# Rows of x and of the output dealt to partitions one at a time in place of in pairs

### What is the reference?

```python
agg = segment_sum(edge_attr, dst, 6250)            # sum of the edge rows of each node
xn  = layernorm(x)
gnn = xn + leaky_relu(agg @ W1.T + b1) @ W2.T + b2
q, k, v = xn @ wq + bq, xn @ wk + bk, xn @ wv + bv   # 8 heads of 32
q, k = elu(q) + 1, elu(k) + 1
mix = (q @ (k.T @ v)) / (q @ sum(k) + 1e-6) @ wo + bo  # per head
x   = x + gnn + mix
# one routing for all tokens (from their mean): the same two experts for every token
y   = layernorm(x)
x   = x + layernorm(y + sum_i w_i * (gelu(y @ W1_i + b1_i) @ W2_i + b2_i)) 
```

### What was edited?

Partition p of tile t now holds node 125t + p: x is loaded and the output stored as 1 KB rows, two for each partition of a block (the rows of the two tiles lie 125 rows apart). aggT is then read in its own order: the two operations of stage 3 that read every other node are replaced by ones that read 250 nodes in a row. The tiles, their sizes, the waits and everything else are as they were.

```diff
-    xv = a["x"].rearrange("(b p t) d -> p b t d", p=TOK, t=2)
+    xv = a["x"].rearrange("(t p) d -> p t d", p=TOK)
...
-                sp.dma_start(x[:, bass.ds(2 * b, 2), :].rearrange("p t d -> p (t d)"),
-                             xv[:, bass.ds(b, 1), :, :].rearrange("p o t d -> p (o t d)")).then_inc(
+                sp.dma_start(x[:, bass.ds(2 * b, 2), :], xv[:, bass.ds(2 * b, 2), :]).then_inc(
                     first_x[b] if isinstance(b, int) and b < 4 else x_in[par], 16)
...
-    def by_tile(t):
-        return t.rearrange("p c (t n) -> p c t n", t=2)
-    def of_block(b):
-        return aggT[:, :, bass.ds(BLK * b + PAD, BLK)].rearrange("p c (n t) -> p c t n", t=2)
...
-                    act.activation(by_tile(ag[0][:, kp]), of_block(k + 1), ACT.Copy).then_inc(gh_ready, 1)
+                    act.activation(ag[0][:, kp], aggT[:, :, bass.ds(BLK * (k + 1) + PAD, BLK)], ACT.Copy)\
+                       .then_inc(gh_ready, 1)
...
-                    pool.tensor_tensor(by_tile(ag[1][:, kp]), of_block(k + 1), by_tile(ag[0][:, kp].bitcast(F32)),
-                                       ALU.subtract).then_inc(gl_ready, 1)
+                    pool.tensor_tensor(ag[1][:, kp], aggT[:, :, bass.ds(BLK * (k + 1) + PAD, BLK)],
+                                       ag[0][:, kp].bitcast(F32), ALU.subtract).then_inc(gl_ready, 1)
...
-    ov = out.rearrange("(b p t) d -> p b t d", p=TOK, t=2)
+    ov = out.rearrange("(t p) d -> p t d", p=TOK)
...
-                sp.dma_start(ov[:, bass.ds(k, 1), :, :].rearrange("p o t d -> p (o t d)"),
-                             o5[:, kp].rearrange("p t d -> p (t d)")).then_inc(out_done[kp], 16)
+                sp.dma_start(ov[:, bass.ds(2 * k, 2), :], o5[:, kp]).then_inc(out_done[kp], 16)
```

### Where does the old version spend its time?

One profiled execution on the slowest core, in us unless ns is written; L12 is line 12 of the kernel. 1 busy time (PEld: TensorE's weight loads), 2 busy tenths in 40 slices (PEclk: granted clock), 3 DMA queues, 4 the chain that ended last, 5 costly groups with the idle time before them and its releaser, 6 DMA issues. The chain is left out here.

```text
span 914.9 us, 21372 instructions
## 1 busy us (share of the span) xinstructions
PE 802.8 (88%) x6996; PEld 693.6 (76%) x6996; DVE 679.4 (74%) x1563; ACT 362.9 (40%) x795; POOL 444.0 (49%) x836
## 2 busy tenths in 40 slices
PE   1578889889989999999989777479999999999992
PEld 0356566666667888888889776379999999999992
DVE  4767777776567788888758999466877777877874
ACT  1132232322325444444455443164444444555550
POOL 5633332332016455455547666014666666666664
PEclk9799999999999999999999999779999999999997
DMA  8899899998789677667000000120000000000001
GB/s 234 270 296 279 252 284 273 261 279 276 265 311 372 241 254 261 238 237 273 24 1 1 0 0 0 39 77 1 23 23 22 21 19 21 19 21 22 22 24 45
DMA packets 67050, 127.72 MB, mean 140 GB/s; under 512 B 3188, under 2 KB 6876, under 8 KB 67014
## 3 DMA queue, kind: packets, MB, share of 16 engines
q1 hardware_dynamic: 64718, 125.18, 42.6%
q10 hardware_dynamic: 2296, 2.09, 0.8%
HBM read 120.85 MB, written 6.40 MB: 139 GB/s over the span
## 5 line engine op out<-in xcount | busy, mean ns | idle before, releaser
L183 PE MATMUL ps<-ring,oh 128*32 128x256 f32 x1664 | 114.6, 395 | 46.8 <-DMA ring<-in_edge 19.9
L243 POOL TENSOR_TENSOR nw<-ny 125x2 f32<-125x2 f32 x150 | 45.6, 304 | 187.8 <-DVE ny L233 180.0
L1162 ACT ACTIVATE g<-ps,eb 128x250 f32<-128x250 f32 x200 | 82.4, 464 | 131.8 <-PE ps L77 131.8
L75 PE MATMUL ps<-xs,e 128*128 128x250 f32 x400 | 116.1, 290 | 3.4 <-DVE e L1346 2.9
L77 PE MATMUL ps<-xs,e 128*128 128x250 f32 x400 | 113.8, 285 | 0.0
L75 PE MATMUL ps<-e,gs 128*125 128x256 f32 x400 | 112.6, 281 | 0.9 <-DVE z L1293 0.9
L76 PE MATMUL ps<-xs,e 128*128 128x250 f32 x400 | 113.3, 283 | 0.0
L183 PEld LDWEIGHTS ps<-ring,oh 128*32 128x32 f32 x1664 | 45.4, 111 | 89.3 <-issue 63.6
L77 PE MATMUL ps<-e,gs 128*125 128x256 f32 x400 | 112.3, 281 | 0.0
L76 PE MATMUL ps<-e,gs 128*125 128x256 f32 x400 | 112.2, 280 | 0.0
L1323 DVE TENSOR_TENSOR gs<-g,gs 128x500 fp32r<-128x500 f32 x100 | 69.4, 696 | 28.1 <-ACT gs L1168 26.8
(11 more groups left out here) (217 smaller groups left out, 2339.8 us busy)
## 6 DMA issues: line engine op xcount, KB each, us to landing
ring<-in_edge SPq DMA_DIRECT2D x104, 1024.0 KB, 8.5
x<-in_x SPq DMA_DIRECT2D x25, 250.0 KB
out_x<-o SPq DMA_DIRECT2D x25, 250.0 KB
raw<-in_w SPq DMA_DIRECT2D x4, 512.0 KB, 5.1
kf<-in_dst_t SPq DMA_DIRECT2D x1, 416.0 KB, 5.6
wraw<-in_wk ACTq DMA_DIRECT2D x1, 256.0 KB, 5.4
wraw<-in_wv ACTq DMA_DIRECT2D x1, 256.0 KB, 7.6
wraw<-in_wq ACTq DMA_DIRECT2D x1, 256.0 KB, 6.3
```

Of the source, the lines that this page charges most:

```text
L75: pe.matmul(out, ah, bh, start=first, stop=False)
L183: last = pe.matmul(psR[32 * g:32 * g + 32, h, :], oh1[:, par, 8 * h + 2 * g + j, :], ring[:, 2 * par + h, g, j * D:(j + 1) * D], start=(j ...
L243: pool.tensor_tensor(w, y, y, ALU.mult).then_inc(root_step, 1)
L1162: last = act.activation(g[:, j, i, :], psF[j][:, i, :], ACT.Gelu, bias=eb1[:, c // FC, c % FC:c % FC + 1])
```

### How long did it take before?

| | |
|---|---|
| median of 3 | 918.61 us (916.64 to 920.42) |
| profiled execution | 916.64 us, span 914.9 us, mean granted clock 0.972 |
| PE busy | 802.8 us (88%) |
| DVE busy | 679.4 us (74%) |
| ACT busy | 362.9 us (40%) |
| POOL busy | 444.0 us (49%) |
| DMA packets | 67,050, 127.72 MB, mean 140 GB/s |

### What was expected?

It took transfers on 16 DMA engines (91% busy) to bound the kernel up to about 220 us, and PE from 260 us. 918.6 + 2.3 (x loads) + 0.3 (last store) - 0.3 (aggT reads) = 921 us, between 917 and 927.

### What happened to the run time?

Change in run time: +0.59%.

The changed kernel takes 923.78 us (median of 20 executions, 919.17 to 928.09) against 918.08 us (20 executions, 915.12 to 923.05): the ratio is 1.0059, with a 95% interval of 1.0044 to 1.0075, so it is slower by 0.6%, 4.0 to 6.9 us. The forecast was 921 us, between 917 and 927, with 28% for slower by over 0.5%. The profiled execution of the changed kernel has a span of 926.7 us, some 5 us more than its median execution, so the two profiles show the differences larger than they usually are.

A forecast was written before the change was run, and what follows sets the result against it.

The forecast's parts named there:

- 3,125 x 12 ns / 16 = 2.3 us: Loads of x, stage 1: 3,125 packets each costing 12 ns more, spread over 16 DMA engines, nearly all reaching the end: 2.3 us.
- at most 0.5 us of it reaches the end: Stage 3's unstrided aggT reads: ScalarE's copies save 1.1 us in all, of which at most 0.5 us shortens the kernel.
- The output stores: Storing the output as 1 KB rows: costs nothing except for the last store, perhaps 0.3 us.
- The strongest way to the other side: x loads spread more evenly over 16 engines, DVE's 40.6 us of waits shrink a tenth: 914 us; faster by over 0.5%: 8%.

### Why was the prediction right in direction and range, and wrong in its terms?

**What happened.** The change made the kernel 5.7 us slower by the medians, 5.4 us by the ratio of 1.0059. It is the difference of two effects, each larger than forecast. Loading and storing in 1 KB rows, alone, made the kernel 7.0 us slower (926.8 against 919.8 us, ratio 1.0070, 1.0048 to 1.0092). Reading aggT without a stride, alone, made it 4.5 us faster by the medians (915.3 against 919.8 us, ratio 0.9960, 0.9941 to 0.9979); in the trace stage 3 took 86.0 us in place of 89.0 us. The two medians leave 2.5 us, less than was measured for both together; 7.0 us and the 3.1 us by which stage 3 got shorter leave 3.9 us, and the intervals allow either. That the time still fell into the range of 917 to 927 us is in part luck: the forecast had the cost of the loads 4.7 us too small and the gain in stage 3 2.8 us too small, and the two errors partly cancel.

**The main cause.** Stage 1 is bound by 5 of the 16 DMA engines, since each load of x has 125 partitions and lands from 5 engines only, which also carry their sixteenth of the edges. Before the change five engines finish an edge load 4 to 6 us after the other eleven (medians). With x's loads split into 112 and 13 partitions, and nothing else, the kernel before falls from 919.8 to 892.1 us. The 1 KB rows put all their additional packets on these five: 25 more per block for each, on top of 64 and 25. With the loads on 16 engines, the changed kernel takes 889.2 us, 3.0 us less than the old one so loaded; no cost of the rows is seen and stage 3's gain is left. There TensorE had become the limit (busy in 120.0 of 120 us), which could hide a cost; what speaks against that stands under what stays open.

**The step that failed: "3,125 x 12 ns / 16 = 2.3 us".** The prediction took the DMA share of 91% for 16 engines equally busy and divided by 16. Divided by the five engines, the same 12 ns a packet would be 7.5 us; the run with all edges in 1 KB rows, below, does not bear out that price, so the near match may be chance. The direction and the path were right (stage 1 is bound by transfers, and the cost passes to the end), the term was mis-sized: 7.0 us measured, with the 1 KB rows alone. The share hid it: in 14% of the time between 60 and 180 us only five to seven packets were under way, and never fewer than five.

**The step on the reads of aggT: "at most 0.5 us of it reaches the end".** With both of the changes the stage got 3.1 us shorter (89.0 to 85.9 us), and with the plain reads alone 3.0 us. The prediction compared GpSimd's strided operation (1,282 ns) with another line's plain one (1,300 ns) and saw no gain; the same operation without the stride took 1,166 ns. And it looked only at what TensorE waited for, not at VectorE's leaky relu, which takes 0.67 us at its shortest and 1.54 us behind GpSimd's subtraction, and fell to 1.38 us with it (medians). How much of the gain ScalarE's shorter copy brings (655 to 617 ns) was not measured apart.

**The output stores** were put at 0.3 us. From the start of the last output sum to the end of the span it was 5.2 us before and 5.4 us after, which agrees.

**The strongest way to the other side** was that twice as many pieces would spread each load more evenly. They did not: the load kept its 125 partitions outermost, and still landed from 5 engines. That an even spread is worth far more than the 4.6 us of that case was shown by the split (27.7 us).

**What stays open** is the size for each packet. 7.0 us over 25 blocks and 25 packets is 11 ns for each more packet on the five engines. With all edges in 1 KB rows, 64 more packets a block on every engine, the kernel took 6.0 us more (924.4 against 918.4 us), only 4 ns each, at which x's rows would cost 2.4 us. While more than 12 packets were under way, the rate between 60 and 180 us was 304 GB/s before, 283 GB/s after and 292 GB/s with the edges in 1 KB rows, so part of the cost is a lower rate with nearly all engines at work; why x's few rows bring as much of it as all the edges' was not found. That the cost needs the five engines rests on one trace of each kernel: with the loads on 16 engines, stage 1 ended 0.5 us later with 1 KB rows (207.8 against 207.3 us), and again 0.5 us later (196.9 against 196.4 us) when TensorE's work was cut so that transfers bound; the times of this last pair are 875.3 us with 2 KB pieces and 875.6 us with 1 KB rows and the plain reads, where the gain of stage 3 alone would have made the second 3 us less. With intervals of 3.5 us either way, a cost of 3 us can still hide there.

### What carries over to other kernels?

Count how many DMA engines carry a transfer, by its landings in the trace, before dividing a cost by 16: here a mean share of 91% was five engines that never rested and eleven that waited for them. If a tile's partition count is no multiple of 16, try it as a multiple of 16 and the rest: here 112 and 13 in place of 125 took 27.7 us off 919.8 us, with one more issue for each load. And where an operation of GpSimd is made shorter, look at which operation of VectorE ends a fixed time after it: the saving may pass through to the busier engine.

### What was not expected of the hardware?

- A load of 125 partitions went through 5 engines, and loads of 112 and 13 partitions through 16 and 13; that was 27.7 us of 919.8 us, for the same bytes and one more issue a block.
- Packets of 2 KB took 84 ns and those of 1 KB 46 ns (medians of the whole run before). Between 60 and 180 us the means were 110 ns before; after, 116 ns and, for x's 1 KB rows, 65 ns.
- Twice as many packets for all edges, 53,248 more in the run, cost 6.0 us, while 3,125 more for x cost about 7 us.
- Reading fp32 with a stride of two elements, in rows of 125 in place of 250, cost GpSimd's subtraction 116 ns in 1,282 and ScalarE's copy 38 ns in 655.
- SyncE's issue of a load of x took 0.38 us before and 2.3 us after (medians), and 4.4 us where x was as before and the edges came in 1 KB rows. No sign was found that this alone cost time: after, SyncE still stood 68.4 of 160 us for a free edge buffer.
